# An 8-head masked attention reordered by row groups, with its last step moved behind later groups

## What was changed

Every transfer of the last 127 rows (inputs and the output) is made as two, of 112 and of 15 rows. In the 8-head layers the hardware loops are gone, and the units run in another order: groups 0 and 1 of each head first (16 units), and then groups 2 and 3, each for all heads (16 units). The value parts of each head are stored to DRAM when they are cut, and loaded again for each of the last 16 units. A group's mask is loaded into one of two buffers. The first head's values are cut in three pieces, of which only the first (4 of 26 row tiles) stands ahead of the units. The sums stay in SBUF, and the finishing of row tiles 0 to 19, ten steps each, is placed between the pairs of the last 16 units; the last six tiles are finished after them. `finish_heads` is gone as a stage.

```diff
+LAST_ROWS = ((0, LAST // 16 * 16), (LAST // 16 * 16, LAST % 16))
-        m.mask = ctx.enter_context(nc.sbuf_tensor("mask", [P, T, T, P], U8))
+        m.mask = ctx.enter_context(nc.sbuf_tensor("mask", [P, 2, GROUPS[0][1], T, P], U8))
-                if layer["H"] > 1:
-                    with ExitStack() as s:
-                        finish_heads(nc, s, m, f"L{n}", layer["H"], layer["elu"], out if n == len(layers) else None)
-                    m.end_stage()
...
                     if last:
-                        sp.dma_start(adj_in[0:LAST, first:first + cols], adj[(T - 1) * P:N, first:first + cols])\
-                          .then_inc(adj_here[q], 16)
+                        for top, rows in LAST_ROWS:
+                            sp.dma_start(adj_in[top:top + rows, first:first + cols],
+                                         adj[(T - 1) * P + top:(T - 1) * P + top + rows, first:first + cols])\
+                              .then_inc(adj_here[q], 16)
...
+    UNITS = [(g, h) for h in range(H) for g in (0, 1)] + [(g, h) for g in (2, 3) for h in range(H)]
+    BOTH = 2 * H
+    HELD = GROUPS[3][0]
+    SPREAD, LAG = 10, 8
+    sums = sb("sums", [P, HELD, H, E])
+    def finishing(n, jp):
+        at = (n - BOTH) * PAIRS + jp - LAG
+        return (at // SPREAD, at % SPREAD) if at >= 0 else (None, None)
...
+            def load_mask(g):
+                t0, cnt = GROUPS[g]
+                sp.dma_start(m.mask[:, g % 2, 0:cnt].rearrange("p t j i -> p t (j i)"),
+                             m.mask_rows[t0:t0 + cnt].rearrange("t p j -> p t j")).then_inc(mask_here[g - 1], 16)
+            def load_parts(n):
+                sp.wait_ge(parts_stored, 16 * UNITS[n][1] + 16)
+                sp.wait_ge(tile_done, tiles_before[n - 2 if n == BOTH else n - 1])
+                sp.dma_start(parts[:, n % 2].rearrange("p j x c -> p (j x c)"), m.parts[UNITS[n][1]])\
+                  .then_inc(parts_here[n % 2], 16)
...
+            def finish_step(t, s):
+                if s == 0:
+                    divide(t)
+                if s == 1:
+                    scale(t)
+                if s == 2:
+                    add_mean(t)
+                if elu:
+                    if s == 8:
+                        lift(t)
+                    if s == 9:
+                        residual(t)
+                        count(t)
+                    return
+                if s == 3:
+                    residual(t)
+                    count(t)
+                if s == 4:
+                    sums_of_halves(t)
+                    moments(t)
+                    variance(t)
+                if s == 9:
+                    normalise(t)
...
+            for s in range(STEPS):
+                cut_first(0, s)
+            for n, (g, h) in enumerate(UNITS):
+                for jp in range(PAIRS):
+                    select_below(n, jp)
+                    if jp > 0:
+                        select_above(n, jp - 1)
...
+                    if n == 0:
+                        for s in range(jp * 3, jp * 3 + 3):
+                            if s < 2 * STEPS:
+                                cut_first(1 + s // STEPS, s % STEPS)
+                    elif n == 1:
+                        if jp >= PAIRS - STEPS:
+                            cut_values(1, jp - PAIRS + STEPS)
+                    elif n < BOTH and h + 1 < H and jp in (5, 6, 8, 10, 12):
+                        cut_values(h + 1, g * 5 + (5, 6, 8, 10, 12).index(jp))
+                    t, s = finishing(n, jp)
+                    if t is not None:
+                        finish_step(t, s)
+                select_above(n, PAIRS - 1)
+            close(len(UNITS) - 1)
+            for t in range(HELD, T):
+                for s in range(SPREAD - 2 if elu else SPREAD - 1):
+                    finish_step(t, s)
...
+                if n >= BOTH:
+                    pe.wait_ge(parts_here[n % 2], (n - BOTH) // 2 * 16 + 16)
+                elif n > 0:
+                    pe.wait_ge(part, parts_made(h))
```

More of the change, by code:

```diff
@@ L355, in load_x @@
                 if last:
-                    sp.dma_start(x_in[0:LAST, p], x[(T - 1) * P:N]).then_inc(x_here[p], 16)
+                    for first, rows in LAST_ROWS:
+                        sp.dma_start(x_in[first:first + rows, p], x[(T - 1) * P + first:(T - 1) * P + first + rows])\
+                          .then_inc(x_here[p], 16)
                 else:
@@ L529, in _, with mask_rows @@
                 dve.sem_inc(y_stored[p], 16)
-            def mask_rows(t, p, c):
+            def mask_rows(t, p, c, left):
                 cols = min(WIDTH, N - c * WIDTH)
@@ L572, in step @@
                 for c in range(CHUNKS):
-                    mask_rows(t, p, c)
+                    mask_rows(t, p, c, left)
                     if behind and c == 1:
@@ L1120, in attend_heads @@
     above = sb("above", [P, W_RING, 2, WIDE // 4], I32)
-    V = sb("V", [P, T, E])
-    rest = sb("rest", [P, T, E])
     parts = sb("parts", [P, 2, T, 2, COLS], BF16)
     halves = sb("halves", [P, WIDE // P, 2, E])
-    sums = sb("sums", [P, 2, WIDE // P, E])
+    sums = sb("sums", [P, HELD, H, E])
+    rden = sb("rden", [P, 2, H])
+    mean, spread, squares, std, rstd = (sb(n, [P, 2]) for n in ("mean", "spread", "squares", "std", "rstd"))
+    with ExitStack() as values_only:
+        early = lambda n, s: values_only.enter_context(nc.sbuf_tensor(f"{name}a_{n}", s, F32))
+        V = early("V", [P, T, E])
+        rest = early("rest", [P, T, E])
@@ L1126, in attend_heads @@
+    share = sb("share", [P, 2, D])
+    neg = sb("neg", [P, 2, D])
+    x_in = sb("x_in", [P, 2, D])
+    y = sb("y", [P, 2, D])
     acc = ctx.enter_context(nc.psum_tensor(f"{name}a_acc", [P, 8, BANK], F32))
     mask = m.mask.bitcast(I32)
[L1128 to L1131, removed]
@@ L1135, in unit @@
[L1135 to L1149, removed]
+    f_here, x_here, stored, parts_here = ([m.sem(f"{name}a_{n}{p}") for p in range(2)] for n in (
+        "f_here", "x_here", "stored", "parts_here"))
@@ L1151, in attend_heads, with parts_made @@
+    finished = y_ready if elu else normal
+    def parts_made(h):
+        return (len(PIECES) + h) * STEPS
+    def finishing(n, jp):
+        at = (n - BOTH) * PAIRS + jp - LAG
+        return (at // SPREAD, at % SPREAD) if at >= 0 else (None, None)
     with nc.Block() as block:
@@ L1180, in _, with load_f @@
[L1180 to L1183, removed]
+            def load_f(n):
+                (t0, cnt), h = GROUPS[UNITS[n][0]], UNITS[n][1]
+                if n >= 2:
+                    sp.wait_ge(sign_made, (n - 1) * T)
+                sp.dma_start(f1_row[:, n % 2, 0:cnt * P], m.rows[h][t0 * P:(t0 + cnt) * P].partition_broadcast(P))\
+                  .then_inc(f_here[n % 2], 16)
@@ new lines, in load_x, with store @@
+            def load_x(t):
+                if t == 0:
+                    sp.wait_ge(part, parts_made(H - 1))
+                if t >= 2:
+                    sp.wait_ge(y_ready, t - 1)
+                sp.dma_start(x_in[:, t % 2], row_tile(m.x, t)).then_inc(x_here[t % 2], 16)
+            def store(t):
+                sp.wait_ge(finished, t + 1)
+                if elu:
+                    sp.dma_start(row_tile(m.y, t), y[:, t % 2]).then_inc(stored[t % 2], 16)
+                    return
+                for first, rows in LAST_ROWS if t == T - 1 else ((0, P),):
+                    sp.dma_start(out[t * P + first:t * P + first + rows],
+                                 neg[first:first + rows, t % 2]).then_inc(stored[t % 2], 16)
@@ new lines, in _ @@
+            for k, (j0, js) in enumerate(PIECES):
+                sp.dma_start(V[:, j0:j0 + js, 0:O], values[0][:, j0:j0 + js]).then_inc(first_here[k], 16)
+                if k == 0:
+                    load_f(0)
+            load_mask(1)
+            for n, (g, h) in enumerate(UNITS):
+                if n + 1 < len(UNITS):
+                    load_f(n + 1)
+                if n < BOTH and g == 0 and h + 1 < H:
+                    sp.wait_ge(part, parts_made(h) - STEPS // 2 + 1)
+                    sp.dma_start(V[:, :, 0:O], values[h + 1]).then_inc(v_here, 16)
+                if n < BOTH and g == 1:
+                    sp.wait_ge(part, parts_made(h))
+                    sp.dma_start(m.parts[h], parts[:, h % 2].rearrange("p j x c -> p (j x c)")).then_inc(parts_stored, 16)
+                if BOTH <= n + 1 < len(UNITS):
+                    load_parts(n + 1)
+                if n in (BOTH - 1, BOTH):
+                    sp.wait_ge(above_made, n * PAIRS)
+                    load_mask(n - BOTH + 3)
+                if n == BOTH:
+                    load_x(0)
+                    load_x(1)
+                for jp in range(PAIRS):
+                    t, s = finishing(n, jp)
+                    if s == SPREAD - 1:
+                        store(t)
+                        load_x(t + 2)
@@ L1192, in _, with bend @@
         def _(act):
-            def signs(pair, k):
```

(170 more changed lines are left out.)

390 lines of the change are left out of this document (108 added, 282 removed).

## The computation

```python
mask = (adj > 0); deg = sum(mask, 1); agg = mask @ x / max(deg, 1)                  # layer 0
out0 = relu(concat([x @ W_self + b_self, agg @ W_nb + b_nb]) @ W_comb + b_comb)
# layers 2 and 3, for each head h
Wh = x @ W[h];  f1 = Wh @ a1[h];  f2 = Wh @ a2[h]
e = leaky_relu(f1[:, None] + f2[None, :], 0.2)
e = where(adj > 0, e, -9e15);  out_h = softmax(e, -1) @ Wh        # then elu in layer 2
x = layernorm(x + concat_h(out_h))                                # after each layer
```

## The kernel as it stood

| | us |
|---|---|
| median of 3 runs | 3727.99 (3727.64 to 3731.81) |
| the profiled execution: its own time, its span | 3730.32, 3728.4 |
| TensorE matmuls busy | 3241.5 (87%) |
| VectorE busy | 2505.5 (67%) |
| ScalarE busy | 2046.1 (55%) |
| wait of ScalarE for the last 127-row load of x, weight folding stage | 9.06 |

### Its profile

The page is one execution under the profiler, slowest core; times in us unless marked ns, Lnnn a source line. Parts: engine busy times, 40 slices in busy tenths (PEclk is TensorE's granted clock), DMA queues, the critical chain, the costliest instruction groups (busy, mean ns, idle before and its releaser), DMA issues. The chain is left out here.

```text
span 3728.4 us, 86166 instructions
## 1 busy us (share of the span) xinstructions
PE 3241.5 (87%) x29919; PEld 3020.5 (81%) x29919; DVE 2505.5 (67%) x5115; ACT 2046.1 (55%) x2738; POOL 242.1 (6%) x329
## 2 busy tenths in 40 slices
PE   7999995859999986999999999709699999999950
PEld 4777774659999965999999999707699999999950
DVE  3444441757777777777777766598777777776668
ACT  3222221433333355877877778435677787877831
POOL 0222220300000030000000000004000000000000
PEclk9999997989999987999999999859899999999985
DMA  5444441731121172110111010176111011110024
GB/s 170 133 125 131 130 129 41 227 115 57 50 60 50 39 213 66 36 32 23 31 33 34 23 32 27 41 215 210 42 32 35 23 34 34 32 32 23 22 73 155
DMA packets 231904, 280.44 MB, mean 75 GB/s; under 512 B 131415, under 2 KB 133521, under 8 KB 231563
## 3 DMA queue, kind: packets, MB, share of 16 engines
q1 hardware_dynamic: 192939, 207.49, 20.3%
q10 hardware_dynamic: 38624, 68.44, 4.9%
HBM read 182.57 MB, written 93.30 MB: 74 GB/s over the span
## 5 line engine op out<-in xcount | busy, mean ns | idle before, releaser
L1351 PE MATMUL L2a_acc<-L2a_parts,L2a_above 128*128 128x195 bf16 x5408 | 940.5, 248 | 37.4 <-DVE L2a_above L1247 27.3
L1351 PE MATMUL L3a_acc<-L3a_parts,L3a_above 128*128 128x195 bf16 x5408 | 942.3, 248 | 35.0 <-DVE L3a_above L1247 32.8
L1353 PE MATMUL L3a_acc<-L3a_parts,L3a_below 128*128 128x195 bf16 x5408 | 942.6, 250 | 3.3 <-issue 3.3
L1353 PE MATMUL L2a_acc<-L2a_parts,L2a_below 128*128 128x195 bf16 x5408 | 940.6, 250 | 0.0
L1203 ACT ACTIVATE L3a_sign<-L3a_f_row,L_f 128x896 int8<-128x896 f32 (+1 forms) x832 | 746.5, 976 | 216.3 <-DVE L3a_below L1240 205.3
L1203 ACT ACTIVATE L2a_sign<-L2a_f_row,L_f 128x896 int8<-128x896 f32 (+1 forms) x832 | 746.8, 976 | 213.1 <-DVE L2a_below L1240 202.5
L1351 PEld LDWEIGHTS L3a_acc<-L3a_parts,L3a_above 128*128 128x128 fp8e4 x5408 | 534.6, 99 | 41.5 <-issue 40.8
L1351 PEld LDWEIGHTS L2a_acc<-L2a_parts,L2a_above 128*128 128x128 fp8e4 x5408 | 534.0, 99 | 40.1 <-issue 39.6
L1353 PEld LDWEIGHTS L3a_acc<-L3a_parts,L3a_below 128*128 128x128 fp8e4 x5408 | 529.0, 98 | 0.6
L1353 PEld LDWEIGHTS L2a_acc<-L2a_parts,L2a_below 128*128 128x128 fp8e4 x5408 | 528.4, 98 | 0.5
L415 ACT ACTIVATE ag_maskT<-ag_pT 128x384 fp32r<-128x384 bf16 (+1 forms) x234 | 112.4, 480 | 445.2 <-PE ag_pT L456 392.4
(11 more groups left out here) (270 smaller groups left out, 5000.3 us busy)
## 6 DMA issues: line engine op xcount, KB each, us to landing
ag_adj<-in_adj SPq DMA_DIRECT2D x50, 576.0 KB
ag_adj<-in_adj SPq DMA_DIRECT2D x25, 511.5 KB
mask_scratch<-ag_bytes SPq DMA_DIRECT2D x26, 416.0 KB, 6.0
mask<-mask_scratch SPq DMA_DIRECT2D x13, 832.0 KB, 6.0
L2a_f_row<-r_scratch SPq DMA_DIRECT2D x16, 448.0 KB
L3a_f_row<-r_scratch SPq DMA_DIRECT2D x16, 448.0 KB
L2f_sums<-sums_scratch SPq DMA_DIRECT2D x26, 260.0 KB
L3f_sums<-sums_scratch SPq DMA_DIRECT2D x26, 260.0 KB
```

Source lines behind the costliest of these rows:

```text
L1351: nc.tensor.matmul(acc[:, r % 8, 0:COLS], high[:, slot, j % 2, i * P:(i + 1) * P], parts[:, hp, j, 0], start=j == 0, stop=False)
L1353: last = nc.tensor.matmul(acc[:, r % 8, 256:256 + COLS], low[:, slot, j % 2, i * P:(i + 1) * P], parts[:, hp, j, 1], start=False, stop=j = ...
```

## Timing with the edit

Change in run time: -7.3%.

The changed kernel takes 3457.64 us (median; 3456.68 to 3460.34), against 3728.4 us for the kernel before on the same chip (3727.64 to 3731.81): a ratio of 0.9273, 95% interval 0.9257 to 0.9289. That is 271 us less. The prediction was 3476 us, 3440 to 3520.

A forecast was written before the change was run, and what follows sets the result against it. The prediction took TensorE to bound both 8-head attentions, with the time lost at their edges. Gains summing to 262 us, less 10 us charged for collisions, loads and square roots, took 3728.4 us to 3,476 us, range 3,440 to 3,520.

The forecast's parts named there:

- 71 + 94 = 165: After layer 2's and layer 3's last sums: finishing 20 of 26 tiles under matmuls gains 71 and 94 us.
- 45 us to the aggregation: Aggregation: TensorE's waits of 21.2 + 18.0 us at the 127-row loads, with their tail, shrink by some 45 us.
- 8 to the folding stage: Folding stage: its last load gives 8 us.
- 10 us a layer: Loop edges of both 8-head attentions: removing TensorE's issue waits gives 10 us per layer, 20 in all.
- 12 us for cutting only 4 of 26 tiles: Head of each 8-head attention: of 15.8 us of cutting a small piece remains, gaining 12 us each, 24 in all.
- The charge of 10 us for collisions: Added cost of 10 us for collisions, loads of parts and masks, and square roots between signs.
- sized the two engines too high: Last 16 units: in a six-tile unit of about 27 us, VectorE near 24 and ScalarE near 26, just under TensorE.
- The way to a slower kernel: VectorE or ScalarE falls behind and instructions arrive late, 4.5 us in each of 64 units: 3,755 us; slower had chance 0.03.

## Review

### Why the prediction was right, and where its terms were off

The measured 3457.64 us lie inside the range, 18 us below the middle. The reason given held: TensorE bounds both 8-head attentions, its matmuls are the same, and the time lay at the edges where it stood idle.

**The main cause: 20 of 26 row tiles are finished behind matmuls.** With all finishing steps put back behind the last unit, and all else of the change kept, the kernel took 3659.05 us instead of 3457.64. That is 201 us of exposed work that the change hides. Set against the stage of the kernel before, which went through a tile of layer 3 in 4.2 us, the change gains 75 us between layer 2's last matmul and layer 3's first (109.1 to 33.9) and 91 us between layer 3's last matmul and the end (131.7 to 40.5): 166 of the 271 us, of which about 10 belong to the split of the last store (below). The prediction had 71 + 94 = 165. The second was a little too high, since four of the last six tiles of layer 3 take 6.1 to 6.3 us and not 4 to 5, of which 1.3 to 1.5 us are a wait for the tile's rows of x. Removing the stage and its trip through DRAM is no gain by itself: with the finishing exposed the two stretches are 114.3 and 162.8 us, longer than with the stage.

**The 127-row transfers: some 60 us, in three places, the last of them within the 91 us above.** The prediction gave 45 us to the aggregation and 8 to the folding stage (the first stage, which multiplies the weights of layer 0 together), and had no term of its own for the last store. With only these transfers split, the kernel of before took 3669.42 us instead of 3730.89, and its trace shows the three: 6.2 us ahead of the aggregation, 47.1 in it and 10.1 at the last store. In the changed kernel the first two are 5.3 and 45.0. The 8 us were too many because, once x came in time, the folding stage ended behind TensorE's last product, for which VectorE then waited 2.5 us. Of the 45.0 us, 39.3 are waits of TensorE that went, as the prediction had read them; the other 5.7 are shorter matmul time, since around its waits at 600 to 630 us the granted clock had been 0.50 to 0.78. DMA moved 26 to 27 GB/s in the long waits, at a busy share of 0.06, one engine of 16; a load of 504 KB in 112 rows lands in 4.1 us. The Trainium skill, DMA: Bandwidth & Descriptors, on why a DMA increments its semaphore by 16, says that a transfer is spread over the largest number of engines up to 16 that divides the slowest dimension of both its sides, and that 127 rows go to one engine. The trace agrees in the share of 0.06; by the same rule 112 rows go to 16 engines and 15 rows to 15.

**The hardware loops: the step that was mis-sized.** The prediction took 10 us a layer from the trace's issue waits of TensorE in layer 2 (10.1 us). With the loops of the kernel before written out and nothing else changed, the matmuls of a layer took 14.9 and 17.7 us less, and the kernel 3697.88 us instead of 3730.89. What the issue waits leave out is mainly the clock. Behind two of layer 2's three edges the granted clock was 0.50 for some 3 and 7 us, and the busy time of its matmuls fell from 940.5 to 936.3 us when the loops were written out; 10.1 and 4.2 make 14.3 of the 14.9. In layer 3 TensorE waited 5.5 us for issues at the edges and 5.0 us for VectorE, and its matmuls' busy time fell by 6.2 us: 16.7 of the 17.7. The Trainium skill, Runtime: NRT & Kernel Launch, on instruction fetch mechanics, says that a taken branch to a page outside the window stalls the engine until that page is fetched. The waits at the loops' edges, up to 2.2 us each for issues on TensorE, fit that, and so do the packets on the instruction queue q14, which fell from 40 to 25 in layer 2's attention; no run here separates the fetch from the rest of a loop's edge.

**The start of each layer: the mirror of that error.** The prediction counted 12 us for cutting only 4 of 26 tiles of values ahead of the units. The first matmul did come 12.6 and 13.1 us earlier. It left out that TensorE then waits for the other pieces inside the first unit (2.4 and 1.2 us in layer 2, 2.4 and 2.1 us in layer 3) and that its matmuls run longer at a granted clock of 0.50: for the first 8.6 us in layer 2, for the first 6.7 us and 3.3 us behind the last of these waits in layer 3, where it is 3 to 4 us with one piece. With the values cut in one piece the first matmul came 12.4 us later, but the stretches of matmuls fell from 940.6 and 942.1 us to 935.5 and 935.7, and the kernel took 3472.43 us. So this part is worth 7 us a layer and not 12, and the unrolling 15 to 18 and not 10. That the two errors cancel is luck: 44 us were predicted for both together, and the traces have 12.6 + 13.1 + 10.8 + 11.9 = 48.

**The charge of 10 us for collisions was not due.** In 426 us of the last 16 units TensorE was busy all the time in either layer, with VectorE at 76 to 79%, ScalarE at 79 to 83% and DMA at 134 GB/s. The prediction had sized the two engines too high, at 24 and 26 us of a unit of 27 us; by these shares they take 20 to 21 and 21 to 22. The way to a slower kernel that it named, in which the two engines or the instructions fall behind by 4.5 us a unit, has nothing in the traces.

**What was missed: 8 us in the one-head attention.** The prediction had no term for it. The mask's two buffers are addressed by constants, where the whole mask was addressed through the loop's register. With the whole mask and its addressing put back in this layer alone, the one-head attention took 522.0 us between its first and last matmul instead of 513.4, and VectorE's waits for issues came back, five of up to 3.3 us, 16.3 us in all. The kernel's own time rose by 4.9 us only, which its scatter does not tell from 8. The missing 8 us and the 10 us of collisions make up the 18 us by which the middle of the range was too high; the other terms nearly cancel.

### What to carry to other kernels

When one engine is saturated in a long stage and idle around it, list the edges and price each from the trace: the last tiles' finishing, the first operand's preparation, a loop's back edge, an odd-sized transfer. A finishing step can go behind later matmuls only if its inputs are complete early, which is what the order by row groups gives; check that the other engines have time to spare in that stretch (here VectorE had 21% and ScalarE 17% or more; how little would do was not tried). A wait of TensorE can cost more than its length, since the matmuls behind it may run at the lower clock: 10.1 us of waits came to 14.9 here. A head start is partly given back where the later pieces are needed. Try each part alone before the next change is built on it.

### What the runs showed that was not expected

Writing a loop out gained 14.9 us in layer 2, where TensorE's issue waits at the loop's edges were 10.1 us; most of the rest was matmul time at a granted clock of 0.50 behind the edges. Two fixed buffers in place of a whole mask addressed by a register took 8.6 us off the one-head attention: VectorE's 16.3 us of waits for issues went, and the packets on the instruction queue q14 in that stretch fell from 31 to 5. That a shorter loop body is fetched less often is the likely reason, but only the mask and its address were varied here, not the body's length. The reordered kernel moves 398.5 MB instead of 280.4 and pays nothing for it that the matmuls show.

The square roots of layer 3 now stand between signs, 20 of them, and cost one table load in all. In the groups of ScalarE (count, busy us, mean ns, idle before), the kernel before has the first row and the changed kernel the second:

```profile
L1418 ACT ACT_TABLE_LOAD x12 | 15.4, 1283 | 45.7 <-PEq L155 24.3 <-DVE L3f_x_out L1525 21.4
```

```profile
L1265 ACT ACT_TABLE_LOAD x1 | 1.3, 1283 | 0.0
```

The loop of the old finishing stage loaded the table once in each of its 12 passes; in the changed kernel one load, ahead of the first square root, serves all 26 and the signs between and behind them.
